# Regrouping TensorE's filler matmuls ahead of the first projection, and one swap in VectorE's last steps

### What does this kernel compute?

```python
def L0(feats, adj_mat, fc_w, fc_b, q_w, q_b, k_w, k_b):
    feat_proj = einsum('bnh,oh->bno', feats, fc_w) + fc_b
    q = einsum('bnh,oh->bno', feat_proj, q_w) + q_b
    k = einsum('bnh,oh->bno', feat_proj, k_w) + k_b
    masked = q + swapaxes(k, 2, 1) + (1.0 - adj_mat) * -1e9
    masked = where(masked >= 0, masked, 0.01 * masked)
    return einsum('bnm,bmh->bnh', softmax(masked), feat_proj) + feats

def L1(x, adj, Wq, bq, Wk, bk, Wv, bv, Wo, bo, gamma, beta):
    q, k, v = (heads(x @ W.T + b) for W, b in ((Wq, bq), (Wk, bk), (Wv, bv)))   # 8 heads of 32
    logits = einsum('bhqd,bhkd->bhqk', q, k) / sqrt(32) + log(clip(adj, 1e-8))[:, None]
    out = einsum('bhqk,bhkd->bhqd', softmax(logits), v)
    return layer_norm(x + merge(out) @ Wo.T + bo) * gamma + beta
```

### What was edited?

`warm_up(10)`, the folded columns, `warm_up(14)` become `warm_up(16)`, the folded columns, `warm_up(5)`. In the last group VectorE's `lower_OT` of the second pair stands ahead of `mean_variance` of the first pair. No result changes.

```diff
             pe.wait_ge(select_step, 1)
-            warm_up(10)
+            warm_up(16)
             pe.wait_ge(folded_loaded, 16 * len(FOLDED))
             for c in range(C):
                 for o in range(C):
                     last = mm(o_ps[:, 2 * c:2 * c + 2], fcw_nat[:, o, c * P:(c + 1) * P], qk_w[:, o, :],
                        start=(o == 0), stop=(o == C - 1))
             last.then_inc(fold_filled, 1)
-            warm_up(14)
+            warm_up(5)
             pe.wait_ge(fcw_split, 2)
...
                 normalise(Group(T - 1), 1)
+                lower_OT(Group(T - 1), 1)
                 mean_variance(Group(T - 1), 0)
-                lower_OT(Group(T - 1), 1)
                 scale_rows(Group(T - 1), 0)
```

### What does the profiler show before the change?

How to read it: one execution, slowest core, us unless ns; L and a number is a source line. 1 busy time by engine, 2 the same in 40 slices (tenths; PEclk the granted TensorE clock), 3 DMA queues, 4 the chain that set the end, 5 groups by cost and what they waited for, 6 DMA issues and landing times.

```text
span 911.1 us, 33403 instructions
## 1 busy us (share of the span) xinstructions
PE 886.0 (97%) x14250; PEld 797.1 (87%) x14250; DVE 691.6 (76%) x1397; ACT 609.8 (67%) x1321; POOL 686.1 (75%) x546
## 2 busy tenths in 40 slices
PE   9899999999999999999999999999999999999975
PEld 7788999989999888999998999999899999897865
DVE  3568778878777867877887877787787778777676
ACT  4565777666677666677766667767667776666543
POOL 2367877787977778887778797777888777867764
PEclk9999999999999999999999999999999999999999
DMA  5102222211221121122122122212112221111011
GB/s 196 48 25 71 72 60 60 60 56 53 71 72 60 49 71 48 60 73 60 60 60 60 48 72 72 60 48 71 49 60 72 60 71 49 37 37 36 26 37 36
DMA packets 33411, 54.32 MB, mean 60 GB/s; under 512 B 2928, under 2 KB 20848, under 8 KB 33264
## 3 DMA queue, kind: packets, MB, share of 16 engines
q1 hardware_dynamic: 33264, 52.19, 18.6%
HBM read 35.40 MB, written 16.78 MB: 57 GB/s over the span
## 4 chain that ended last, share of the span: by engine, by line
PE 92%; DVE 4%; ACT 2%; issue 1%; POOL 1%; DVEq 0%; ACTq 0%
PE f_ps L338 39%; PE a_ps L514 9%; PE s_ps L436 7%; PE a_ps L482 7%; PE f_ps L395 6%; PE s_ps L455 6%; PE o_ps L490 6%; PE s_ps L449 3%; PE a_ps L507 3%; PE f_ps L385 1%; PE f_ps L378 1%; DVE neg_max L1067 1%; PE s_ps L357 1%; PE s_ps L442 1%; ACT probs L766 1%
## 5 line engine op out<-in xcount | busy, mean ns | idle before, releaser
L1381 POOL TENSOR_TENSOR probs<-probs,adj_clip 128x512 f32<-128x512 f32 x252 | 335.5, 1348 | 98.7 <-ACT probs L766 98.3
L1067 DVE TENSOR_REDUCE neg_max<-s_ps 128x4 f32<-128x512 f32 x256 | 163.5, 679 | 3.2 <-PE s_ps L436 3.2
L1060 DVE SCALAR_TENSOR_TENSOR x1T<-f_ps,cols,xT_in 128x512 f32<-128x512 f32 x64 | 48.1, 751 | 148.3 <-PE f_ps L395 148.0
L766 ACT ACTIVATE probs<-s_ps 128x512 f32<-128x512 f32 x256 | 132.6, 603 | 29.9 <-PE s_ps L455 26.9
L1393 POOL TENSOR_TENSOR out_gamma<-scaled,rows 128x512 f32<-128x512 f32 x63 | 84.5, 1341 | 25.4 <-DVE scaled L1134 25.4
L1095 DVE TENSOR_TENSOR OT_lo<-OT,OT_hi 128x512 fp32r<-128x512 f32 x64 | 87.4, 1366 | 2.0 <-ACT OT_hi L745 2.0
L1373 POOL TENSOR_TENSOR x1T_lo<-x1T,x1T_hi 128x512 fp32r<-128x512 f32 x62 | 77.8, 1272 | 12.6 <-ACT x1T_hi L734 12.6
L1367 POOL TENSOR_TENSOR atten<-exp,rinv 128x512 f32<-128x512 f32 x32 | 33.3, 1041 | 70.0 <-DVE rinv L1053 70.0
L1402 POOL TENSOR_TENSOR out_sb<-out_gamma,rows 128x512 f32<-128x512 f32 x63 | 82.1, 1303 | 0.2
L1362 POOL TENSOR_TENSOR xT_lo<-xT_in,xT_hi 128x512 fp32r<-128x512 f32 x62 | 79.0, 1294 | 4.1 <-ACT xT_hi L712 4.1
L780 ACT ACTIVATE log_var<-mean_var,eps_col 128x2 f32<-128x2 f32 x64 | 18.9, 296 | 94.4 <-DVE mean_var L1114 93.5
(11 more groups left out here) (133 smaller groups left out, 2628.4 us busy)
## 6 DMA issues: line engine op xcount, KB each, us to landing
xT_in<-in_xT SPq DMA_DIRECT2D x32, 512.0 KB, 3.6
out<-out_sb SPq DMA_DIRECT2D x63, 256.0 KB, 2.2
adj_in<-in_adj SPq DMA_DIRECT2D x32, 256.0 KB, 2.8
adjT_in<-in_adjT SPq DMA_DIRECT2D x32, 256.0 KB, 3.2
w_in<-in_wT SPq DMA_DIRECT2D x1, 1024.0 KB, 8.1
fcw_nat<-in_fc_w SPq DMA_DIRECT2D x1, 256.0 KB, 3.0
fcw_in<-in_fc_wT SPq DMA_DIRECT2D x1, 256.0 KB, 4.6
rows<-in_row_vectors SPq DMA_DIRECT2D x1, 256.0 KB, 9.7
```

The costliest lines, as they stand in the source:

```text
L766: fn(probs[p][:, r, :, :, :], s_ps[r][:, :], ACT.Exp).then_inc(exp_ready, 1)
L1067: v.tensor_reduce(neg_max[:, r, :], s_ps[r][:, :].rearrange("p (j n) -> p j n", j=S * C), AX_X, ALU.max, negate=True).then_inc(max_ready, 1)
L1381: g_.tensor_tensor(probs[p][:, r, :, :, :], probs[p][:, r, :, :, :], adj_clip[:, S * p:S * (p + 1), :].unsqueeze(2).to_broadcast([P, S, C, ...
```

### What were the times without the change?

| what | value |
|---|---|
| time, median of 3 runs (lowest, highest) | 911.63 us (910.68, 912.96) |
| the profiled execution: its time, its span | 913.25 us, 911.1 us |
| PE, DVE, POOL, ACT busy, share of the span | 97%, 76%, 75%, 67% |
| granted TensorE clock, mean over the span | 0.998 of full speed |
| PE's share of the chain that ended last | 92% |
| last of the weight loads (`rows`): issued, issue to landing | 4.79 us, 9.7 us |

### Faster or slower?

New time over old: 1.0015, so close to no change.

| | before | after |
|---|---|---|
| median of 20 runs (lowest, highest) | 911.6 us (910.68, 913.33) | 913.2 us (911.66, 915.78) |
| mean of the 20 | 912.03 us | 913.24 us |
| ratio | | 1.0015, 95% interval 1.0009 to 1.0022 |
| the profiled execution: its time, its span | 913.25 us, 911.1 us | 913.64 us, 911.7 us |
| PE, DVE, POOL, ACT busy, share of the span | 97%, 76%, 75%, 67% | 97%, 76%, 75%, 67% |

The kernel became slower by 0.15%: small, but clear of the noise. The medians differ by 1.6 us and the means by 1.2. The two traces differ in three places.

A forecast was written before the change was run, and what follows sets the result against it. The prediction took TensorE, held by filler at the start and busy 97% of the time between the ends, as the bound: 911.63 - 1.8 (start) + 0.9 (end) = 910.7 us, 8 in 10 between 909.0 and 912.6.

The forecast's parts named there:

- a loss of 0.9 us at the end: Last group: first pair's statistics 1.42 us later, GpSimd had only 0.53 us idle there, so the end comes 0.9 us later.
- The start gains 1.8 us: Start: sixteen fillers raise the clock before the folded columns; first projection 2.4 us earlier, part lost again, 1.8 us counted.
- its operands would be ready at about 9.4 us as before: Start: the split, operand of the first projection, stays ready at about 9.4 us; five fast fillers end near 9.6.
- the last weight load would take back 0.6 of 2.4 us: Start: ScalarE waits for the last weight load, landing at about 14.5 us, leaving 1.8 of 2.4 us.
- Between the two ends what is gained passes through: Between start and end: TensorE is busy 97% of the time, so the start's gain or loss should reach the end.
- The strongest way to a slower time: Start: clock not raised before folded columns, split ready only near 10.5 us, no gain, end costs 0.9 us; about 913.0 us.

### Why was the prediction wrong?

The prediction was 910.7 us (909.0 to 912.6), 0.9 us faster, of which 1.8 us gained at the start and 0.9 lost at the end; measured were 913.2 us, 1.6 slower. That the change stays within 0.3% was right, its direction and the range were not.

**The main cause of the slower time is the swap at the end, which costs 1.15 us in every traced execution that has it**, while the gain at the start, which was to outweigh it, came to no more than 0.3 us on average, which is within the spread. VectorE now waits for the second pair's upper half while the first pair's statistics could run. From TensorE's last matmul to the issue of the last stores all five traces with the old order show 4.26 us, and the three with the new order 5.40 to 5.42, also with the swap made alone. TensorE does not use the earlier lower half: it comes from filler and transposes without idling. This step of the prediction, a loss of 0.9 us at the end, was right in its mechanism and 0.25 us too small: it left out that GpSimd's and VectorE's products with gamma would then start together (0.97 instead of 0.72 us for GpSimd's).

**"The start gains 1.8 us" is the step that failed.** It took one trace of before, in which the clock rises only in the second burst of fillers and the first projection starts at 11.96 us, for every execution. Traced again with nothing changed, the same kernel had its clock up after the first ten, the first projection at 9.54 us and a span 2.2 us shorter. Of 79 executions of before 42 are of the short kind (mean span 909.2 us) and 37 of the long one (911.2). Between 19 and all 37 of the long ones had the late rise, as far as their spans and mean clocks tell, so a start that always has the early one is worth an estimated 0.5 to 0.9 us on average (2 us times 19 or 37 in 79). With the changed start alone even less was measured: ratio 1.0000 (0.9989 to 1.0011), mean span 909.9 us beside 910.2 for before on the same chip.

What the chain of the one trace said was true of that trace. With the new order of fillers all four traces show the clock rising among the sixteen, and the first projection at 8.8 to 10.4 us. The prediction had said that its operands would be ready at about 9.4 us as before, and that the last weight load would take back 0.6 of 2.4 us; measured were a first projection 2.92 us earlier and a lead of 2.28 us at 36 us, so 0.64 us were taken back.

The Trainium skill, TensorE: Matmul & The Clock Gate, "What's actually happening", says that the number of matmuls at the lower clock varies from run to run for one and the same kernel. By that rule the trace of before could not stand for the others; the traces here agree: the first ten fillers took 4.63 us with the folded columns at the lower level behind them in one execution, 4.47 with these at the higher in another.

**"Between the two ends what is gained passes through" did not hold in every execution.** In the trace after, TensorE's clock fell to 1.2 GHz at 826 us, after waits of TensorE as the kernel leaves its steady loop, and 1.6 us of the lead were gone by 832 us. It is not bound to that place, as with the start alone it fell at about 878 us, and with these waits filled at about 891 us; in one trace of before it did not fall although the program stood at the same point at the same microsecond. The two later falls cost next to nothing. With the start alone TensorE was 0.34 us ahead of that trace of before at 36 us (35.36 against 35.70) and 0.39 us ahead at its last matmul (901.62 against 902.01), with the fall in between. With the waits filled it was 1.05 us behind at 826 us and 1.02 behind at its last matmul (903.03).

The mean granted clock counts such falls. The three traces with one read 0.996 or 0.997, the five without 0.998 or 0.999. At 0.997 or less were 35 of 79 executions of before, 4 of 11 with the swap alone, 8 of 11 with the start alone, 8 of 11 with the start changed and those waits filled, and 24 of 32 of after. (TensorE's longer idle time at the end, which comes with the swap, lowers this mean by 0.0006 only, and the two traces with the swap and without a fall read 0.998.) Together that is 39 of 90 with the old order of fillers and 40 of 54 with the new one, more than chance would give (about 1 in 2000 by Fisher's exact test, with the chips taken together). So the new start goes with more falls, and this may well be what takes back its gain: in after the 24 executions have a mean span of 911.5 us and the other eight one of 910.3. This is a difference between groups and no run isolates it. Why the clock falls more often with the new order is not shown.

In means of spans the changes made one by one give -0.3 us for the start and +1.0 for the swap, each from 11 executions on one chip with a standard error of about 0.3 to 0.4 us; both together give +1.1 (911.2 for after, 910.1 for before). So the swap has the size that the traces show, and the two together leave at most a few tenths for anything else. The 1.6 us between the two medians is in part luck: 11 of the 20 executions of before lay in the lower clump, so that their median of 911.6 us fell there, while the 52 executions of before on the chip of the last runs have a median of 912.4. The means differed by 1.2 us, and by 1.0 when both kernels ran again.

The strongest way to a slower time that the prediction named, that the sixteen fillers would not raise the clock in time, did not happen in any trace. That its 913.0 us is close to the measured 913.2 is luck, and its own terms add up to 912.5 only (911.63 + 0.9), with nothing said for the rest.

### What carries over to other kernels?

A single trace shows one draw of when TensorE's clock rises. Before a saving in the warm-up is counted, look at the list of all times of the kernel: here two clumps 2 us apart meant that a part of the executions had the saving already, and only the share of the others counted. A mean over the whole span hides a short fall of the clock: one of some 3.5 us changed it by 0.002 here, so compare with a trace that is known to have none.

An operation moved ahead of another on an engine with a fixed order costs the wait in front of it as well as its length, for all that stands behind: here VectorE stood 1.59 us in front of it. It is worth that only if whoever waits for its result is idle; here TensorE's rows without idle time said that it was not.

### What did the runs show that was not expected?

- TensorE fully busy from 1.05 us on had its clock raised among the first ten 512-column fillers in one execution and not in another, with one and the same program.
- In the traces of before the moment of this rise goes through the whole kernel almost undiminished: 2.2 us at 36 us, and 2.2 us in a span of 909 us.
- The clock fell in or behind stretches with waits at 826, 878 or 891 us, or not at all before TensorE's end. It cost 1.6 us at 826 us, and at 878 us nothing that shows: 0.34 us ahead of an execution without the fall at 36 us, 0.39 at the last matmul.
- A mean granted clock of 0.997 or less had 40 of 54 executions with the new order of fillers and 39 of 90 with the old one.
- A GpSimd product of 128x256 elements took 0.97 us instead of 0.72 us when VectorE's product of the same kind started just ahead of it; where GpSimd's started first, VectorE's took 0.60 us instead of 0.43.
